# Attention keys: reciprocal deviations repeated by TensorE, or by transfers through memory

### What is the reference?

```python
def _ln(t, w, b):
    m = jnp.mean(t, axis=-1, keepdims=True)
    v = jnp.var(t, axis=-1, keepdims=True)
    return (t - m) * jax.lax.rsqrt(v + EPS) * w + b
...
    k_dca = _ln(kv_dca[:, :, 0], kn_dca_w, kn_dca_b)      # 16 rows of context
    q = _ln((x @ Wq + bq).reshape(b, s1, H, HD), qn_w, qn_b)
    kv = jnp.concatenate([y_main @ Wk + bk, y_main @ Wv + bv], axis=-1)
    k = _ln(kv[..., :HD], kn_w, kn_b)                     # 1484 rows of context
    ctx = _attn(qT, k.transpose(0, 2, 1, 3), v.transpose(0, 2, 1, 3))
    ctx_dca = _attn(qT, k_dca.transpose(0, 2, 1, 3), v_dca.transpose(0, 2, 1, 3))
    ctx = ctx + DCA_WEIGHT * ctx_dca
    return ctx @ Wo + bo
```

### What does the change do?

The `R` units and VectorE's multiplications are taken out. SyncE writes the reciprocal deviations of a sequence to a scratch tensor in HBM (4 transfers), waits for these, and reads them back repeated over 15 rows each (8 transfers of 30 x 1500 values, the repeat as the outermost dimension). GpSimd multiplies the keys of both groups by these tiles, from SBUF to SBUF. To have time for this, 4 of the 6 key projections of a sequence are done in the last four steps of the iteration before, `var` moves from step 8 to step 3 and the Newton step from the end of the iteration to its middle, the values' projections to steps 2 to 7; the unscaled keys get a second buffer, and the loop one more iteration at its start. The rows of the two heads in a strip are interleaved, and the values lie with a stride of 17 columns where it was 32, which makes room in SBUF.

```diff
-                spread[32 * c + 8 * g + h, g, r:r + 15] = -0.5
...
 class WideRing(Ring):
-    ORDER = [("S0", SCORES), ("R01", SCORES), ("S1", SCORES), ("R10", SCORES), ("S2", SCORES), ("T1", CONTEXT),
-             ("S3", SCORES), ("R11", SCORES), ("S4", SCORES), ("S5", SCORES), ("S6", SCORES), ("S7", SCORES), ("T0", SCORES),
-             ("S8", SCORES), ("var", KEYS), ("S9", SCORES), ("S10", SCORES), ("S11", SCORES), ("R00", KEYS)]
+    ORDER = [("S0", SCORES), ("S1", SCORES), ("S2", SCORES), ("T1", CONTEXT), ("S3", SCORES), ("var", KEYS), ("S4", SCORES),
+             ("S5", SCORES), ("S6", SCORES), ("S7", SCORES), ("T0", SCORES), ("S8", SCORES), ("S9", SCORES), ("S10", SCORES),
+             ("S11", SCORES)]
...
 class KeyRing(Ring):
-    ORDER = [("V0", SCORES), ("K00", KEYS), ("K01", KEYS), ("K02", KEYS), ("K10", KEYS), ("K11", KEYS), ("K12", KEYS),
-             ("V1", SCORES), ("V2", SCORES), ("V3", SCORES), ("V4", SCORES), ("V5", SCORES)]
+    ORDER = [("K11", KEYS), ("K12", KEYS), ("V0", SCORES), ("V1", SCORES), ("V2", SCORES), ("V3", SCORES),
+             ("V4", SCORES), ("V5", SCORES), ("K00", EARLY), ("K01", EARLY), ("K02", EARLY), ("K10", EARLY)]
...
         @block.sync
+            def spread_r(n):
+                sp.wait_ge(newton, 2 * n.b + 2)
+                if n.b > 0:
+                    for g in range(G):
+                        sp.wait_ge(r_loaded[g], 64 * n.b)
+                for c in range(4):
+                    w = VC if c < 3 else VC + DCA
+                    sp.dma_start(r_rows[:, c * VC:c * VC + w], r[32 * c:32 * c + H, 0:w]).then_inc(r_written, 16)
+                sp.wait_ge(r_written, 64 * (n.b + 1))
+                for g in range(G):
+                    if n.b > 0:
+                        sp.wait_ge(k_ready[g], 2 * n.b)
+                    for j in range(4):
+                        rows = r_rows[8 * g + 2 * j:8 * g + 2 * j + 2].unsqueeze(0).broadcast_to([15, 2, SK])
+                        sp.dma_start(r_wide[g][32 * j + 2:32 * j + 32], rows).then_inc(r_loaded[g], 16)
...
         @block.tensor
-            def unit_r(it, n, g, h):
-                ps, full = put_wide(it, f"R{g}{h}")
-                pe.wait_ge(newton, 2 * n.b + 2)
-                for c in (2 * h, 2 * h + 1):
-                    w = VC + DCA if c == 3 else VC
-                    m = pe.matmul(ps[:, c % 2, 0:w], spread[32 * c:32 * c + 32, g, :], r_neg[32 * c:32 * c + 32, 0:w],
-                                  start=True, stop=True)
-                m.then_inc(full, 1)
...
-                    if i % 2 == 0 and c < 2:
-                        sl, used = D_RING.place(it.plus(-1 if i == 0 else 0), f"R{g}{c}")
-                        pe.wait_ge(wide_free[sl], used + 1)
+                    if i % 6 in (0, 2):
+                        pe.wait_ge(k_ready[g], 2 * n.b + 1 + c)
...
+                for i in range(12):
+                    unit_es(it, i, scores, context)
...
+                    if i < 2 and keys:
+                        unit_k(it, 1, i + 1)
+                    if 2 <= i < 8 and scores:
+                        unit_v(it, i - 2)
+                    if i == 3 and keys:
+                        unit_var(it)
+                    if i >= 8 and early:
+                        unit_k(it, (i - 8) // 3, (i - 8) % 3)
+            for b in range(-3, B):
...
         @block.gpsimd
+            def normalise(n, g):
+                pool.wait_ge(r_loaded[g], 64 * (n.b + 1))
+                if n.b > 1:
+                    pool.wait_ge(score_full, 12 * (n.b - 2) + 6 * g + 6)
+                pool.tensor_tensor(kT[n.par][g][:, 0:BANK], kc[n.par][:, g, 0:BANK], r_wide[g][:, 0:BANK], ALU.mult).then_inc(k_ready[g], 1)
+                pool.tensor_tensor(kT[n.par][g][:, BANK:MAIN], kc[n.par][:, g, BANK:MAIN], r_wide[g][:, BANK:MAIN], ALU.mult)
+                pool.tensor_tensor(k_dca[n.par][g][:, DROW:DROW + DCA], kc[n.par][:, g, DCOL:KW], r_wide[g][:, MAIN:SK], ALU.mult).then_inc(k_ready[g], 1)
...
+                if keys:
+                    squares(it, 1, 1)
                 if before:
                     divide(old, 1)
+                if keys:
+                    squares(it, 1, 2)
+                if scores:
+                    normalise(cur, 1)
...
+                if early:
                     squares(it, 0, 0)
                     squares(it, 0, 1)
+                if keys:
+                    normalise(new, 0)
+                if early:
                     squares(it, 0, 2)
                     squares(it, 1, 0)
...
         @block.vector
-            def normalise(it, n, g, h):
-                ps, free = take(it, f"R{g}{h}")
-                c = slice(h * 2 * VC, (h + 1) * 2 * VC)
-                ins = dve.tensor_tensor(kT[n.par][g][:, c].rearrange("p (k c) -> p k c", k=2), kc[:, g, c].rearrange("p (k c) -> p k c", k=2),
-                                        ps[:, :, 0:VC], ALU.mult)
...
+                if keys:
+                    variances(it)
                 if scores:
                     maxima(it, 4)
                     maxima(it, 5)
+                if keys:
+                    newton_step(new)
```

More of the change, by code:

```diff
@@ L37 @@
 KB = KP // 32
+HV = HD + 1
+VW = H * HV + 16
 KB_MAIN = MAIN // 32
@@ L54, in tables @@
     rot, const = np.zeros((128, 128)), np.zeros((128, 128))
-    var_sel, spread = np.zeros((128, G, 32)), np.zeros((128, G, 128))
+    var_sel = np.zeros((128, G, 32))
     own = np.zeros((128, 2))
     for h in range(8):
-        r = 32 * (h // 2) + 2 + 15 * (h % 2)
         one = 32 * (h // 2) + h % 2
-        rot[h * HD:(h + 1) * HD, r:r + 15] = z
+        r = slice(one + 2, 32 * (h // 2 + 1), 2)
+        rot[h * HD:(h + 1) * HD, r] = z
         const[h * HD:(h + 1) * HD, one] = 1.0
-        own[r:r + 15, h % 2] = own[one, h % 2] = 1.0
+        own[r, h % 2] = own[one, h % 2] = 1.0
         for g in range(G):
-            var_sel[r:r + 15, g, 8 * g + h] = 1.0 / HD
-            for c in range(4):
-                spread[32 * c + 8 * g + h, g, r:r + 15] = -0.5
-                spread[32 * c + 16, g, one] = -0.5
-    var_sel[0, 0, 16] = 1.0
+            var_sel[r, g, 8 * g + h] = 1.0 / HD
     p = np.arange(128)
@@ L71, in tables @@
     parts = dict(
-        rot=rot, const=const, ones_row=(p[:, None] % 32 < 2), var_sel=var_sel, spread=spread, own=own,
+        rot=rot, const=const, ones_row=(p[:, None] % 32 < 2), var_sel=var_sel, own=own,
         query=np.stack([p < S1, (p >= S1) & (p < PR)], 1), blocks=blocks, dims=p[:, None] % HD == np.arange(HD))
@@ L88, in plus @@
         return At(self.b + k)
-KEYS, SCORES, CONTEXT = range(3)
+EARLY, KEYS, SCORES, CONTEXT = range(4)
 class Ring:
-    FIRST = -2
-    AHEAD = {KEYS: 2, SCORES: 1, CONTEXT: 0}
+    FIRST = -3
+    AHEAD = {EARLY: 3, KEYS: 2, SCORES: 1, CONTEXT: 0}
     def __init__(self, slots):
@@ L157, in __init__ @@
         self.y = sb("y", [128, KB, 32])
-        self.kc = sb("kc", [128, G, KP])
-        self.v_dca = [sb(f"v_dca{i}", [128, H, 2 * HD]) for i in range(2)]
+        self.kc = [sb(f"kc{i}", [128, G, KP]) for i in range(2)]
+        self.v_dca = [sb(f"v_dca{i}", [128, VW]) for i in range(2)]
         self.m_rows = [sb(f"m_rows{g}", [128, 2, 128]) for g in range(G)]
@@ L268, in _ @@
             pool.memset(sh.y[:, KB_MAIN:KB, :], 0.0).then_inc(zeroed, 1)
-            pool.memset(sh.kc[:, :, MAIN:DCOL], 0.0)
-            pool.memset(sh.kc[:, :, KW:KP], 0.0)
             for i in range(2):
+                pool.memset(sh.kc[i][:, :, MAIN:DCOL], 0.0)
+                pool.memset(sh.kc[i][:, :, KW:KP], 0.0)
                 pool.memset(sh.v_dca[i][:], 0.0)
@@ L454, in attention @@
         k_dca = [[sb(f"k_dca{i}{g}", [128, 128]) for g in range(G)] for i in range(2)]
-        v = [sb(f"v{i}", [128, KT, H, 2 * HD]) for i in range(2)]
+        v = [sb(f"v{i}", [128, KT, VW]) for i in range(2)]
         q_cur = [sb(f"q_cur{i}", [128, 2 * G, PR]) for i in range(2)]
@@ L463, in attention @@
         newt = sb("newt", [128, VC + DCA])
-        r_neg = sb("r_neg", [128, VC + DCA])
+        r = sb("r", [128, VC + DCA])
+        r_rows = nc.dram_tensor("a_r_rows", (H, SK), F32).ap()
+        r_wide = [sb(f"r_wide{g}", [128, SK]) for g in range(G)]
         pt = [sb(f"pt{i}", [128, 2, 4, PR]) for i in range(2)]
@@ L488, in attention @@
         newton = sem("newton")
+        r_written = sem("r_written")
+        r_loaded = [sem("r_loaded0"), sem("r_loaded1")]
+        k_ready = [sem("k_ready0"), sem("k_ready1")]
         m_parts = sem("m_parts")
@@ L500, in attention @@
         D_RING, K_RING = WideRing(2), KeyRing(1)
-        N_ZEROED = 11 + 6
+        N_ZEROED = 13 + 2 + 6
         @block.sync
         def _(sp):
-            for b in range(1, B):
-                sp.wait_ge(y_turned, b)
-                sh.load_y(sp, a, b)
+            def spread_r(n):
[13 more added lines that the diff above has]
+                        sp.dma_start(r_wide[g][32 * j + 2:32 * j + 32], rows).then_inc(r_loaded[g], 16)
```

(157 more changed lines are left out.)

8 lines of the change are left out of this document (2 added, 6 removed).

### What did one profiled run look like?

The page is one execution under the profiler, slowest core; times in us unless marked ns, Lnnn a source line. Parts: engine busy times, 40 slices in busy tenths (PEclk is TensorE's granted clock), DMA queues, the critical chain, the costliest instruction groups (busy, mean ns, idle before and its releaser), DMA issues. The chain is left out here.

```text
span 1626.5 us, 65863 instructions
## 1 busy us (share of the span) xinstructions
PE 1462.1 (90%) x30511; PEld 958.7 (59%) x30511; DVE 897.4 (55%) x1379; ACT 714.3 (44%) x1046; POOL 357.7 (22%) x565
## 2 busy tenths in 40 slices
PE   2558999999999999999999999999999844999858
PEld 2412666666666666666666666666666734456417
DVE  4335666666666666666666666666666235312312
ACT  2212555555555555555555555555555411110103
POOL 0012223323222233322223333222231021000000
PEclk9767999999999999999999999999999965999959
DMA  4021111121111111111111121111100084000181
GB/s 99 0 38 20 22 22 23 27 36 23 22 23 22 22 23 32 31 22 23 22 22 22 23 35 28 22 22 23 22 4 3 3 223 102 0 1 4 31 184 46
DMA packets 234737, 55.85 MB, mean 34 GB/s; under 512 B 204320, under 2 KB 233824, under 8 KB 234464
## 3 DMA queue, kind: packets, MB, share of 16 engines
q1 hardware_dynamic: 234464, 51.64, 16.3%
HBM read 49.78 MB, written 1.84 MB: 32 GB/s over the span
## 5 line engine op out<-in xcount | busy, mean ns | idle before, releaser
L766 ACT ACTIVATE a_pt<-score 128x896 f32<-128x896 f32 x384 | 352.7, 918 | 252.0 <-PE score L598 180.3
L920 DVE TENSOR_REDUCE a_m_part<-wide 112x2 f32<-112x1024 f32 x256 | 313.8, 1226 | 252.6 <-PE wide L579 252.6
L598 PE MATMUL score<-a_q_max,a_kT 32*128 32x112 f32 x6144 | 441.5, 282 | 4.3 <-ACT a_pt L766 4.1
L579 PE MATMUL wide<-a_kT,a_q_cur 32*112 32x512 f32 (+1 forms) x1536 | 419.8, 622 | 12.6 <-DVE a_kT L907 9.8
L598 PEld LDWEIGHTS score<-a_q_max,a_kT 32*128 32x128 f32 x6144 | 373.3, 186 | 6.4 <-ACT a_pt L766 6.4
L843 POOL TENSOR_TENSOR a_sq<-kc 128x512 f32<-128x512 f32 x192 | 198.4, 1040 | 187.6 <-ACT kc L781 98.4
L655 PE MATMUL acc<-a_pt,a_v 128*32 128x56 f32 x12288 | 231.9, 216 | 0.0
L655 PEld LDWEIGHTS acc<-a_pt,a_v 128*32 128x32 f32 x12288 | 174.7, 110 | 95.9 <-issue 65.9
L579 PEld LDWEIGHTS wide<-a_kT,a_q_cur 32*112 32x112 f32 x1536 | 106.4, 171 | 190.2 <-issue 121.3
L533 PE MATMUL key<-a_yT,wk 128*32 128x512 f32 (+1 forms) x1536 | 201.4, 597 | 14.9 <-ACT kc L781 8.5
L546 PE MATMUL key<-wv,a_yT 128*32 128x256 f32 x3008 | 201.7, 381 | 0.0
(11 more groups left out here) (226 smaller groups left out, 1549.9 us busy)
## 6 DMA issues: line engine op xcount, KB each, us to landing
y<-in_ctx_dram SPq DMA_DIRECT2D x128, 184.0 KB
w_up<-in_Wg_dram SPq DMA_DIRECT2D x16, 352.0 KB
w_up<-in_Wu_dram SPq DMA_DIRECT2D x16, 352.0 KB
w_down<-in_Wd_dram SPq DMA_DIRECT2D x16, 352.0 KB
y<-in_ctx_dram SPq DMA_DIRECT2D x128, 1.5 KB
y<-in_ctx_dram SPq DMA_DIRECT2D x128, 2.0 KB
q_x<-in_x_dram SPq DMA_DIRECT2D x1, 1792.0 KB, 8.0
x_tokens<-in_x_dram SPq DMA_DIRECT2D x1, 1792.0 KB, 7.8
```

The costliest lines, as they stand in the source:

```text
L579: m = pe.matmul(ps[0:PR, j % 2, 0:w], q_cur[n.par][r, g, :], kT[n.par][g][r, c * BANK:c * BANK + w], start=True, stop=True)
L598: m = pe.matmul(score[:, j % 2, k * PR:(k + 1) * PR], kT[it.par][g][r, t * 128:(t + 1) * 128], q_max[g][r, 0, :], start=True, stop=(t < KT ...
L766: act.activation(pt[e % 2][:].rearrange("p j k q -> p j (k q)"), score[:, :, 0:4 * PR], ACT.Exp).then_inc(probs_done, 1)
L920: ins = dve.tensor_reduce(m_part[g][0:PR, pairs, c], ps[0:PR], AX.X, ALU.max)
```

### How fast was the old version?

| | |
|---|---|
| time, median of 3 runs | 1633.6 us (1630.94 to 1636.79) |
| the profiled execution's own time | 1628.3 us |
| its span | 1626.5 us |
| TensorE matmuls (PE) | 1462.1 us, 90% of the span |
| VectorE (DVE) | 897.4 us, 55% |
| ScalarE (ACT) | 714.3 us, 44% |
| GpSimd (POOL) | 357.7 us, 22% |
| transfers | 55.85 MB, mean 34 GB/s |

### What was predicted before the run?

The prediction took TensorE to bound the loop and summed 1633.6 - 100 (R units) - 5 (wait for scaled keys) + 12 (start) = 1541 us. It gave 1542 us, 8 times in 10 between 1524 and 1580 us, faster 0.92.

### Did it help?

Change in run time: -4.6%.

The changed kernel takes 1558.98 us (median of 4 runs, 1555.26 to 1561.38) against 1633.88 us for the kernel before in the same comparison: ratio 0.954, 95% interval 0.9514 to 0.9565. That is faster, inside the range that was given and 17 us above the predicted 1542 us.

A forecast was written before the change was run, and what follows sets the result against it.

The forecast's parts named there:

- TensorE is the bound, and what leaves its order leaves the time: Loop over sequences: TensorE busy 198.33 of 200 us at full clock, so work removed from its program order shortens the time.
- 128 units of repeating matmuls at 0.78 us each, 100 us: TensorE's R units, 4 per sequence in 32 sequences, 0.78 us from unit start to next work: 100 us removed.
- Some 5 us for the wait of 0.27 us for keys scaled by VectorE: TensorE's wait for a key scaled by VectorE goes with the R units: some 5 us over the loop.
- 105 us in the sum over all 32: Loop's forecast saving: 100 us for the R units and some 5 us for the wait for scaled keys.
- The round trip hides in the loop: Writing reciprocals to memory and reading them repeated: scaled keys ready before the next iteration's scores, so no steady-loop cost.
- 3 and 4 to 6 us were estimated: Round trip: 3 us for the write to memory, 4 to 6 us for the first group's four transfers.
- the row of 1792 KB that the estimate used: Profile row behind the transfer estimate: one transfer, taken as 1.79 MB, landed in 8.0 us.
- 1040 ns for 512 columns: GpSimd's assumed rate for 1500 added columns in each of two groups: about 6.1 us per sequence, not the bound.
- the forecast of 28 and 33 us into the iteration: Steady loop: scaled keys stand at about 28 us, before the next iteration's first score unit at 33.
- 12 us more at the start: Kernel's start: nothing covers the round trip or the added iteration, about 12 us more.
- The predicted 93 us: Whole kernel's forecast saving, from the sum 1633.6 - 100 - 5 + 12 = 1541 us.

### Why was the prediction right, and what in it was off?

The kernel became faster because TensorE, which is busy nearly all of the time, lost the four matmul units per sequence that repeated the reciprocal deviations over the rows: putting units of that shape back into the changed kernel, read by nobody, cost 2.34 of the 2.90 us that each sequence had gained. The other 0.56 us belongs to the last step of each iteration, which VectorE held: its twelfth maximum and, behind that, its multiplication of the next sequence's first keys, for which TensorE's next scores waited. Taking only the matmuls out of the kernel before gave 1591.5 us, 1.71 us less per sequence; moving one statement there as well, so that the first keys are multiplied ahead of the twelfth maximum, gave 1560.56 us, another 1.05 us per sequence: nearly the whole gain, without transfers and with VectorE's multiplications still in place. The two shares depend on the order in which they are taken, since the last step becomes as short as it is now only when both its matmul unit and VectorE's chain are out of the way.

**TensorE is the bound, and what leaves its order leaves the time.** Right. It was busy 198.33 of 200 us before and all 200 after, and the units put back were paid for again.

**128 units of repeating matmuls at 0.78 us each, 100 us.** Right in kind, too large. The step took the time from the unit's start to the next work's start. With the unit present the time from the last scores' start to the values' start was 1.14 us, without it 0.54 us: it cost 0.60 us there, and 2.34 us for the four units of a sequence. Some of the 0.78 us was the hand-over, which does not vanish but passes to the neighbours. At 2.34 us per sequence the 30 full sequences gave some 70 us.

**Some 5 us for the wait of 0.27 us for keys scaled by VectorE.** Too small, also as a sum: 0.27 us in 32 sequences would be 8.6 us, and the trace of the kernel before has 27 such waits between 200 and 1150 us, 7.6 us together. The larger error is in the reading: the row showed the wait that was left while a unit of matmuls stood ahead of it. With the matmuls taken out and the order kept, TensorE waited 0.98 us at this place, and the iteration's last step stayed at 3.74 us, so the unit's removal alone bought nothing there. The change had to make the keys ready sooner as well; that it did so is worth 0.56 us per sequence beside the matmuls, 17 us in 30 sequences. The two errors of size go opposite ways: 70 + 17 = 87 us, and 85.1 us was measured over sequences 1 to 30, against 105 us in the sum over all 32. That the sum came so near owes something to this.

**The round trip hides in the loop.** Right: without its transfers a sequence takes 33.03 us too. At the start the write took 2.9 us and the first group's four reads 6.6 us to GpSimd's start, where 3 and 4 to 6 us were estimated (the row of 1792 KB that the estimate used is 1.84 MB and not 1.79, which changes little). GpSimd's multiplications were under-estimated: 1040 ns for 512 columns came from squares, which read one tile twice; the multiplications of two different tiles took 1277 ns for 512 columns and 2271 for 972, with the 16 columns of the short part about 7.6 us per sequence and not 6.1. GpSimd has room for that (busy 108.64 of 200 us), but the margin was smaller than forecast: the first scaled keys stood 2.3 us ahead of the scores that read them (731.54 and 733.83 us), where the forecast of 28 and 33 us into the iteration left 5.

**12 us more at the start.** Too large for the executions profiled: the first exponential came 4.7 us later (171.6 against 166.9 us), and without the trip 5.7 us sooner than with it. These are differences of single executions in which the granted clock at the start differs: it rose from 0.50 to 1.00 for the loop at 143.8 us in the kernel before, but at 165.6 us in that kernel without the repeating matmuls, whose first exponential came at 175.3 us with no trip at all. Within the changed kernel's own trace TensorE was idle for 8.10 us until the first scaled keys came.

**Left out of the sum: the last sequence.** It took 35.9 us instead of 29.0, because the granted clock fell to 0.50 about 6 us after its first exponential, where in the kernel before it held 1.00 for 21.6 us. Why it fell sooner stays open. The new order projects the last values earlier and leaves TensorE less busy ahead of this sequence, and with these projections put later in that one iteration the last sequence took 28.4 us in the execution profiled; but the kernel before without the repeating matmuls kept its late projections, and there the clock fell after 8.8 us, and after 3.8 us with the first keys multiplied sooner (34.3 and 37.0 us). The Trainium skill, in "TensorE: Matmul & The Clock Gate", part 1, says that a gate sets this clock to one of two rates, 1.2 or 2.4 GHz, by how busy the engine has lately been; windows of 10 us around the fall agree on the two rates (1.00 and 0.50, with 0.53, 0.64 and 0.87 where the fall lay inside the window). The seven profiles do not show what decides the moment of the fall.

The predicted 93 us against 73.1 us between the profiled executions thus part into 105 instead of 85.8 us in the loop, 12 instead of 4.7 us at the start, and 8 us at the end (6.9 and 1.1) that were not foreseen.

### What carries over to other kernels?

To price a unit in an engine's order, compare the time between its two neighbours with and without it, at another place of the same trace where they meet directly; the unit's own start-to-start time holds a hand-over that stays. A short wait behind a unit that is to go is the remainder of a longer one: follow the chain that ends it, and ask when its end would stand without the unit. And look at the iterations in which parts of the work are missing: here TensorE's clock fell in the last one, at a different moment in each kernel profiled, and its time went from 28.4 to 38.1 us with it. Before such a difference is put down to a change, it has to be seen in more than one execution.

### What did the runs show that was not expected?

- GpSimd's and VectorE's instructions became longer beside one another where VectorE read two operands from SBUF. With VectorE's multiplications reading ones from SBUF and no longer the PSUM tile, GpSimd's longest multiplication of the context took 2113 ns, where the longest of the kernel before was 407. The instructions of that tile in the kernel before without the repeating matmuls (ns as minimum, median and maximum):

```profile
L841 POOL TENSOR_TENSOR a_o_mean<-a_o_turned,a_o_rec x64: 401/407/2113, 194.2 to 1266.7; 128x128 f32<-128x128 f32 x64
```

  In the changed kernel's start VectorE's first Newton instruction, with two operands in SBUF, took 1.38 us (from 122.57 us) beside a GpSimd square of 1.04 us (from 122.50), and 0.55 us as the mean in the loop (6.6 us for 12). The Trainium skill, in "GPSIMD Engine Reference", section "Key points", names contention of the two engines for SBUF with VectorE instructions that have two SBUF inputs; the traces agree and add these sizes. What it costs a kernel as a whole was not measured.
- SyncE needs long to issue the repeated reads: eight of them took 6.91 us in the loop and 6.99 us at the start, 0.87 us each. GpSimd needs only the first four to start: of the about 9.5 us from the reciprocals (124.55) to its start (134.03), 2.9 went to the write and 6.6 to these four, of which some 3.5 us were their issue.
